# Finishing the last two attention blocks together, with the gate's transposes and logits made inside the attention stage

## What was changed

The first `ffn` keeps its gate weights, biases and turned biases (`ws`, `bs`, `b1T`) for the second, which no longer loads or makes them. The transposes, copies and logits of the second `ffn` move to the end of `attend`, the copies all on ScalarE. The next to last block is no longer finished by itself: its statistics are made in one go with those of the last block, its rows are normalised on ScalarE, the last block's projections are added in two halves, and the root's iteration has three rounds in place of four. The bias is added to `X` chunk by chunk under blocks 2 to 9 in place of by eight chunks under blocks 2 and 3. SyncE signals the end of the loading stage before it issues the loads of `X`, and that of the attention before the stores of the rows. In the last stage VectorE clears no semaphores.

```diff
+    def phase(self, final=False):
 
 
         self.last, self.handles, self.earlier = self.handles, [], dict(self.times)
+        if final:
+            self.last = []
         self.freed, self.sems = self.sems, self.ctx.enter_context(ExitStack())
         yield
...
+        ws, bs, b1T, lgT = (route[n] for n in ("ws", "bs", "b1T", "lgT"))
+        b1r = sb("b1_rows", [E * FC, P])
         b2 = sb("b2", [P, E, C])
...
-            sp.wait_ge(s["ws_padded"], START + 1)
-            sp.dma_start(ws[:, :, 0:E], w["ws"].rearrange("(k p) e -> p k e", p=P)).then_inc(ws_loaded, 16)
-
-            sp.dma_start(bs[:, :], w["bs"].rearrange("(o e) -> o e", o=1).to_broadcast([P, E])
-                         ).then_inc(w_small, 16)
-            sp.dma_start(b1r[:, :], w["b1"].rearrange("e (f p) -> (e f) p", p=P)).then_inc(w_small, 16)
+            if x_loaded is not None:
+                sp.wait_ge(s["ws_padded"], START + 1)
+                sp.dma_start(ws[:, :, 0:E], w["ws"].rearrange("(k p) e -> p k e", p=P)).then_inc(ws_loaded, 16)
+                sp.dma_start(bs[:, :], w["bs"].rearrange("(o e) -> o e", o=1).to_broadcast([P, E])
+                             ).then_inc(w_small, 16)
+                sp.dma_start(b1r[:, :], w["b1"].rearrange("e (f p) -> (e f) p", p=P)).then_inc(w_small, 16)
...
                 sp.wait_ge(rows_kept, 2 * 16 * NB)
-            sp.wait_ge(s["xn_turned"], START + KC * NB)
+            if x_loaded is not None:
+                sp.wait_ge(s["xn_turned"], START + KC * NB)
...
-            for part in range(PARTS):
-                turn_block(2 * part, 0)
-                turn_block(2 * part + 1, 1)
...
+            if x_loaded is not None:
+                for part in range(PARTS):
+                    turn_block(2 * part, 0)
+                    turn_block(2 * part + 1, 1)
...
+            else:
+                pe.wait_ge(w_small, START + 16)
 
...
-                for blk in range(1, NB, 2):
-                    if blk == NB - 1:
-                        bias_columns()
-                    for k in range(KC):
-                        dve.wait_ge(s["xn_turned"], START + KC * blk + k + 1)
-                        dve.wait_ge(s["xT_used"], START + max(blk - 3, 0))
-                        dve.tensor_copy(xT[:, blk % 4, k, :], turns[1][k][:, :]).then_inc(xT_copied[1], 1)
...
             sp.dma_start(raw[:, :], consts_dram[:, 0:NKEPT]).then_inc(loaded, 16)
+            core.end(sp, "sp")
             for blk in range(NB):
                 sp.dma_start(X[:, blk * CPB:(blk + 1) * CPB, :],
                              x_dram[blk * BLK:(blk + 1) * BLK, :].rearrange("(c p) d -> p c d", p=P)
                              ).then_inc(x_loaded[blk], 16)
...
                 load_group(sp, g, rows_loaded[g % 2])
-            for i in range(NB):
-                sp.wait_ge(s["rows_ready"], START + i + 1)
+            core.end(sp, "sp")
+            for i in (*range(NB - 2), NB - 1, NB - 2):
+                if i == NB - 2:
+                    sp.wait_ge(s["row_normalised"], START + CPB)
+                else:
+                    sp.wait_ge(s["rows_ready"], START + min(i + 1, NB - 1))
                 for dst, src in ((xn_dram, room), (out_dram, X)):
                     sp.dma_start(dst[i * BLK:(i + 1) * BLK, :].rearrange("(c p) d -> p c d", p=P),
                                  src[:, i * CPB:(i + 1) * CPB, :]).then_inc(rows_kept, 16)
-            core.end(sp, "sp")
...
+            def evacuate_late(i):
+                for k in range(KC):
+                    act.wait_ge(s["rows_turned"], START + KC * i + k + 1)
+                    act.wait_ge(s["xT_used"], START + max(i - 3, 0))
+                    act.copy(xT_late[:, i % 4, k, :], turns[i % 2][k][:, :]).then_inc(s["late_copied"], 1)
+
+            def copy_logits(half):
+                act.wait_ge(s["xT_used"], START + 4 * (half + 1))
+                return act.copy(lgT[:, half, :], lgTp[half][:, :])
+
+            for i in range(NB - 2):
+                evacuate_late(i)
+            copy_logits(0)
+            act.wait_ge(s["late_shift"], START + 1)
+            for c in range((NB - 2) * CPB, (NB - 1) * CPB):
+                act.activation(room[:, c, :], X[:, c, :], ACT.Identity, bias=shift[:, c:c + 1], scale=rs[:, c:c + 1]
+                               ).then_inc(s["row_normalised"], 1)
+            evacuate_late(NB - 2)
+            evacuate_late(NB - 1)
+            copy_logits(1).then_inc(s["late_copied"], 1)
+            act.wait_ge(s["late_copied"], START + KC * NB + 1)
             core.end(act, "act")
...
-            for n in hosted[NG * QB]:
-                project(n)
+
+            def turn_late(i):
+                if i == NB - 2:
+                    pe.wait_ge(s["row_normalised"], START + CPB)
+                else:
+                    pe.wait_ge(s["rows_ready"], START + min(i + 1, NB - 1))
+                pe.wait_ge(s["late_copied"], START + KC * max(i - 1, 0))
+                for k in range(KC):
+                    for c in range(CPB):
+                        m = pe.transpose(turns[i % 2][k][:, c * P:(c + 1) * P],
+                                         room[:, i * CPB + c, k * P:(k + 1) * P], ident[:, :])
+                    m.then_inc(s["rows_turned"], 1)
+
+            def logits_late(part):
+                pe.wait_ge(s["late_copied"], START + KC * 2 * (part + 1))
+                for k in range(KC):
+                    for i in (2 * part, 2 * part + 1):
+                        at = i % 4 * TILE
+                        m = pe.matmul(lgTp[i // 4][at:at + TILE, :], ws[:, k, :], xT_late[:, i % 4, k, :],
+                                      start=(k == 0), stop=(k == KC - 1))
+                        if k == KC - 1:
+                            m.then_inc(s["xT_used"], 1)
+
+            def project_late():
+                pe.wait_ge(s["added"], START + len(places))
+                pe.wait_ge(s["yo_ready"], START + NG // 2 * QB)
+                for c in range(CPB):
+                    m = pe.matmul(ps[6 + c // 2][:, c % 2 * C:(c % 2 + 1) * C], yo[:, QB - 1, c * P:(c + 1) * P],
+                                  wp[:, KC - 1, :], start=True, stop=True)
+                    if c % 2 == 1:
+                        m.then_inc(s["projected"], 1)
+
+            turn_late(0)
+            turn_late(1)
+            project_late()
+            for part in range(1, PARTS):
+                turn_late(2 * part)
+                turn_late(2 * part + 1)
+                logits_late(part - 1)
+            logits_late(PARTS - 1)
             core.end(pe, "pe")
...
-            def statistics(i):
-                a, b = i * CPB, (i + 1) * CPB
-                for c in range(a, b):
+            def moments(i):
+                for c in range(i * CPB, (i + 1) * CPB):
                     seq.mark(dve.bn_stats(st[:, c, :], X[:, c, :]))
+
+            def statistics(a, b):
                 seq.wait()
...
-                for _ in range(4):
+                for _ in range(3):
...
-                    if c == CPB - 1 and g % GPB == GPB - 1:
+                    if c == CPB - 1 and g % GPB == GPB - 1 and (g < NG - 1 or q < QB - 2):
+                        i = g // GPB * QB + q
                         dve.wait_ge(s["added"], START + n + 1)
-                        statistics(g // GPB * QB + q)
+                        moments(i)
+                        statistics(i * CPB, (i + 1) * CPB)
                         if g == NG - 1:
-                            normalise(g // GPB * QB + q)
+                            normalise(i)
 
             for blk in range(NG * QB):
                 additions(blk)
                 head_outputs(blk)
-                if blk in (2, 3):
-                    for a, b in QUARTERS[2 * (blk - 2):2 * (blk - 1)]:
+                if 1 < blk < 2 + NB:
+                    if blk == 2:
                         dve.wait_ge(x_again, START + 16 * PARTS)
-                        dve.tensor_tensor(X[:, a:b, :], X[:, a:b, :],
-                                          bias[:, :].unsqueeze(1).to_broadcast([P, b - a, C]), ALU.add
-                                          ).then_inc(s["biased"], 1)
-                    dve.wait_ge(s["biased"], START + 2 * (blk - 1))
+                    for c in range((blk - 2) * CPB, (blk - 1) * CPB):
+                        dve.tensor_tensor(X[:, c, :], X[:, c, :], bias[:, :], ALU.add).then_inc(s["biased"], 1)
+                    dve.wait_ge(s["biased"], START + CPB * (blk - 1))
                 if blk == (NG - 1) * QB:
                     dve.wait_ge(s["scored"], START + (NG - 1) * UNITS)
                     for i in range(NB // B * (B - 1)):
                         normalise(i)
-            additions(NG * QB)
+            dve.wait_ge(s["added"], START + len(places))
+            moments(NB - 2)
+            for half in range(2):
+                dve.wait_ge(s["projected"], START + len(places) + half + 1)
+                c = (NB - 1) * CPB + 2 * half
```

(102 more changed lines are left out.)

## The computation

```python
x = x + 0.5 * ffn(layernorm(x), Ws, bs, W1, b1, W2, b2)
x = x + attn(layernorm(x), W_qkv, b_qkv, W_proj, b_proj)      # rope, causal softmax, projection
x = x + 0.5 * ffn(layernorm(x), Ws, bs, W1, b1, W2, b2)

def ffn(x, Ws, bs, W1, b1, W2, b2):                            # E = 8 experts, k = N / E = 512
    route_prob = softmax(xf @ Ws + bs).T
    route_vals, routes = top_k(route_prob, k)                  # each expert takes its 512 best rows
    h = gelu(einsum('ekd,edf->ekf', xf[routes], W1) + b1)
    out = (einsum('ekf,efd->ekd', h, W2) + b2) * route_vals
    return zeros.at[routes].add(out)
```

## Where the time went without the edit

| what | value |
|---|---|
| median of three runs | 1356.04 us |
| profiled execution, own time | 1354.34 us |
| profiled execution, span | 1352.6 us |
| TensorE busy (matmul) | 1200.1 us, 89% |
| ScalarE busy | 874.2 us, 65% |
| VectorE busy | 675.0 us, 50% |
| GpSimd busy | 372.5 us, 28% |
| chain that ended last | PE 73%, DVE 12%, ACT 7%, issue 4%, DMA 3% |
| L1643, an addition into one 128x256 chunk of `X`, 64 times | 421 ns each |
| stretch 1031 to 1048 us | TensorE busy 4.13 us of 17, granted clock 0.50 |
| stretch 1048 to 1065 us | TensorE busy 16.90 us of 17, granted clock 0.88 |

### One profiled run, no edit

One profiled execution on the slowest core, in us unless ns is written; L12 is line 12 of the kernel. 1 busy time (PEld: TensorE's weight loads), 2 busy tenths in 40 slices (PEclk: granted clock), 3 DMA queues, 4 the chain that ended last, 5 costly groups with the idle time before them and its releaser, 6 DMA issues.

```text
span 1352.6 us, 20431 instructions
## 1 busy us (share of the span) xinstructions
PE 1200.1 (89%) x7704; PEld 677.3 (50%) x7704; DVE 675.0 (50%) x1542; ACT 874.2 (65%) x1164; POOL 372.5 (28%) x421
## 2 busy tenths in 40 slices
PE   2789999995679779999999999999994888999996
PEld 1336998994345423333333333333332435998995
DVE  5577777753578821211112332111345578777762
ACT  4503546552458779899999999899992302646642
POOL 0004566562100221312121212121300004466562
PEclk9757999998789979899999999999997758999998
DMA  7801444543444987707070707070302401445531
GB/s 235 310 1 42 115 129 115 132 78 82 141 149 168 189 233 161 95 1 92 4 96 1 95 1 95 1 95 1 126 32 93 157 0 32 125 103 136 136 73 22
DMA packets 81548, 131.69 MB, mean 97 GB/s; under 512 B 7208, under 2 KB 61192, under 8 KB 78088
## 3 DMA queue, kind: packets, MB, share of 16 engines
q1 hardware_dynamic: 68456, 110.36, 32.4%
q0 software_dynamic: 12992, 20.00, 8.6%
HBM read 88.06 MB, written 42.21 MB: 96 GB/s over the span
## 4 chain that ended last, share of the span: by engine, by line
PE 73%; DVE 12%; ACT 7%; issue 4%; DMA 3%; POOL 1%; SPq 1%; ACTq 0%; DVEq 0%; POOLq 0%
PE psum L1465 19%; PE psum L1449 13%; PE psum L662 9%; PE psum L663 9%; PE psum L664 9%; PE psum L1477 3%; DVE junk L767 3%; PE psum L1368 2%; ACT probs L1344 2%; PE psum L640 2%; DMA qk_dram<-qk_parts 2%; PE psum L608 1%; PE psum L655 1%; DVE hot L825 1%; ACT room L460 1%
## 5 line engine op out<-in xcount | busy, mean ns | idle before, releaser
L1344 ACT ACTIVATE probs<-psum 128x1024 f32<-128x1024 f32 (+3 forms) x640 | 512.9, 932 | 29.6 <-PE psum L1449 26.8
L1465 PE MATMUL psum<-probs,v_ones 128*32 128x512 f32 (+3 forms) x2560 | 304.6, 549 | 4.4 <-POOL probs L1254 2.5
L1449 PE MATMUL psum<-q_rows,k_rows 49*128 49x512 f32 (+3 forms) x1280 | 233.3, 433 | 12.9 <-ACT probs L1344 9.7
L1254 POOL TENSOR_SCALAR_AFFINE_SELECT probs<-probs 128x256 f32<-128x256 f32 x256 | 110.5, 438 | 458.1 <-ACT probs L1344 455.0
L1449 PEld LDWEIGHTS psum<-q_rows,k_rows 49*128 49x128 f32 x1280 | 107.6, 187 | 247.1 <-ACT probs L1344 223.0
L417 POOL DMA_INDIRECT xg<-xn_dram,idx x64 | 119.8, 1872 | 299.8 <-DVE idx L839 285.2
L498 ACT ACTIVATE hT<-psum,b1T 128x512 f32<-128x512 f32 x128 | 88.0, 689 | 158.5 <-PE psum L664 158.5
L1643 DVE TENSOR_TENSOR X<-X,psum 128x256 f32<-128x256 f32 x64 | 26.9, 421 | 275.3 <-PE psum L1477 275.1
L662 PE MATMUL psum<-weights_upper,hT_upper 128*128 128x256 f32 x512 | 146.2, 286 | 0.0
L663 PE MATMUL psum<-weights_rest,hT_upper 128*128 128x256 f32 x512 | 143.9, 281 | 0.0
L664 PE MATMUL psum<-weights_upper,hT_rest 128*128 128x256 f32 x512 | 143.1, 279 | 0.0
(11 more groups left out here) (197 smaller groups left out, 1579.4 us busy)
## 6 DMA issues: line engine op xcount, KB each, us to landing
room<-in_L_ffn_W_dram SPq DMA_DIRECT2D x32, 1024.0 KB, 5.7
qk_dram<-qk_parts SPq DMA_DIRECT2D x16, 1024.0 KB, 6.6
q_rows<-qk_dram SPq DMA_DIRECT2D x42, 256.0 KB
k_rows<-qk_dram SPq DMA_DIRECT2D x42, 256.0 KB
X<-in_L_attn_x_dram SPq DMA_DIRECT2D x8, 512.0 KB, 8.5
xn_dram<-room SPq DMA_DIRECT2D x4, 1024.0 KB, 4.3
x_dram<-X SPq DMA_DIRECT2D x1, 4096.0 KB, 17.2
X<-x_dram SPq DMA_DIRECT2D x8, 512.0 KB, 6.0
```

The costliest lines, as they stand in the source:

```text
L1254: pool.affine_select(blk, blk, [[0, 2], [1, P]], ALU.is_ge, 0.0, base=0, channel_multiplier=-1).then_inc(s["masked"], 1)
L1344: act.activation(pr_[:, n % RING_P, :, c0:BLK], src[:, n % RING_S, :, c0:BLK], ACT.Exp, scale=SCALE).then_inc(s["expd"], 1)
L1449: m = pe.matmul(ps[2 * (n % RING_S) + tl][:, c0:BLK], kr[g % 2][rows, pr, kt * P:(kt + 1) * P], qr[g % 2][rows, pr, q * BLK + c0:(q + 1) * ...
L1465: m = pe.matmul(ps[6 + blk % 2][32 * j:32 * j + 32, c0:BLK], va[:, b * TC + kt, (h0 + j) * VW - HS * (g % 2):(h0 + j) * VW - HS * (g % 2) ...
```

## On the chip

New time over old: 0.9829, so faster.

| | before | changed |
|---|---|---|
| median, first comparison (4 runs each) | 1356.24 us | 1331.47 us (1328.92 to 1334.37) |
| ratio, with its 95% interval | | 0.9829 [0.9807, 0.9851] |
| median, second comparison | 1352.96 us (11 runs) | 1330.67 us (6 runs), ratio 0.9839 [0.9808, 0.9869] |
| profiled execution, span | 1352.6 us | 1331.6 us |

What follows compares the result with a forecast made beforehand. The prediction placed the gain at the start and in the serial chain after TensorE's long attention loop. Its sum was 1356 - 4 (start) - 10.5 (seam), near 1341 us, range 1334 to 1347.

Steps and rivals of the forecast that it cites:

- the seam: Serial chain between attention and second ffn: second logits addition moves from 1065.55 to near 1055, a gain of 10.5 us.
- The start: Loading stage: with SyncE's signal ahead of its load issues, VectorE's first statistics begin near 8, not 12.82; 4 us gained.
- the first rows: At the start: the first blocks of the input should have landed when VectorE begins near 8 us.
- Taking the next to last block's work from ahead of the last output: At the attention's end: block 6's statistics and normalising leave VectorE; last output about 6 us forward, near 1027.7.
- The chain behind it: Behind the last output: joint statistics and shift end near 1036, block 6's normalising 1041, last logits copy 1047, b2 lands 1053.
- TensorE's clock: At the seam: TensorE kept busier, at a clock above 0.50, could add a microsecond or two, outside the sum.
- The wait for b2: New stage's first transposes wait for b2's load, issued only once ScalarE has ended: 4.9 us to landing, near 1053.
- The bias: Additions into X under the attention's short blocks: no gain in the sum, only a possible loss from 32 chunk additions.
- the strongest way to lose: 32 bias additions, 13.5 us together, delay outputs of blocks 4 to 9 and stall TensorE: 1355 us; doubted, same-time chance 0.05.
- the search: Behind the second logits addition: unchanged, and moves forward whole.

## Looking back

### Why the prediction was right in its direction and wrong in its size

The forecast was 1341 us, 15 below 1356; the kernel took 1331.47, 24.8 below, and 22.3 below in a second comparison. The main cause of the gain is the seam between the attention and the second `ffn`, 12.6 us of the 21.0 between the first two traces (11.3 in the second trace of the changed kernel). The start gave 4.3 us there, and adding the bias in narrow pieces, which the forecast counted as nothing, gave 4.1.

**The start: 4 us said, 4.3 to 4.5 measured in the first two traces; the size was right.** VectorE had waited for SyncE's end, which stood behind eight issues of loads. Its first statistics moved from 12.82 to 8.36 us, and the first gather by 4.3 us. One step of it missed: the first rows were said to have landed by then, and VectorE still waited 2.59 us for them. With SyncE's end put back alone, the changed kernel took 1337.14 us, 4 to 5 us more by the ratios. Over eight traces the first gather begins at 101.0 to 102.2 us where SyncE's end stands ahead of its loads and at 106.4 to 107.3 where it stands behind, 5.4 us apart on average, so the term is rather larger than the first two traces show.

**The seam: 10.5 us said, 12.6 measured in the first trace and 11.2 to 11.3 in three more; mechanism right, size low.** From the output before the last to the second addition of logits it is 67.1 us in both traces with the old seam, and 54.4, 55.8, 55.8 and 55.9 with the new one. Taking the next to last block's work from ahead of the last output was said to be 6 us and is 5.7: the last output follows the one before it after 27.24 us in place of 32.94. Done alone on the kernel before, the joint finishing (one set of statistics for the last two blocks, the next to last normalised on ScalarE, the last projections added in two halves) took it from 1353.33 to 1348.13 us. The chain behind it was said to take 25.3 us from the last projection's input to the landing of b2, the biases of the second layer, and took 22.9 in the first trace: the joint statistics and shift ended 7.7 us behind that input (8.3 said), block 6's normalising 12.1 (13.3 said), the last copy of logits 17.5 (19.3 said). The term missed most is TensorE's clock: the prediction allowed it "a microsecond or two" outside the sum. The eight passes of the last projection took 3.79 us when TensorE had idled 8.22 us before them, and 1.97 us when it had idled 0.53. It is the joint finishing that gave this back and not the moved transposes: in the kernel before with the joint finishing alone TensorE idled 2.43 us and the passes took 1.97, in the changed kernel without it TensorE idled 5.80 us and they took 3.71. The granted clock was 1.00 of full speed (2.4 GHz) over the 17 us from 1014 us of the changed kernel, and 0.50 (1.2 GHz) in the idle stretch from 1031 to 1048 us before. The rest of what the first trace won was luck: the 16 transposes of the last two blocks took 1.96 us at full clock in it, and 3.40 to 3.62 us in the three others with this seam, where the granted clock fell to half (0.53 over them in the second trace of the changed kernel). The wait for b2 was named and priced at 4.9 us; it is 4.8, and is now the longest wait of the chain at the seam.

**The bias: the step that failed.** The prediction put the additions of the bias at nothing in its sum and named their splitting as the strongest way to lose, 13.5 us if 32 of them held up the short blocks. In the changed kernel they held up nothing, and the stretch between the outputs of blocks 3 and 5, in which two wide ones had stood, fell from 22.8 to 18.7 us. The two wide ones after block 2 had no mask beside them, and from block 0 to 3 it is 59.5 us before and after. The prediction looked at VectorE's own backlog and not at who runs beside it. Two additions of 128x2048 took 4.78 us; GpSimd's masks beside them took 2.40 and 2.45 us in place of 0.41, TensorE waited 1.02 and 1.47 us for masks, and the granted clock fell to 0.91 and 0.74 over two stretches of 10 us, which is 7 us at the half clock. Narrow additions in the old places, under the same two blocks, took 6.15 us of VectorE in one piece, longer than before, and still the stretch was 18.96 us. The kernel took 1351.34 us against 1353.33, with an interval that reaches to no gain. The wide ones put into the changed kernel brought the stretch back to 22.61 us. So it is the width and not the load.

The Trainium skill, "SBUF — State Buffer", section "Who interferes with whom", says that a VectorE instruction with two inputs in SBUF contends with a GpSimd instruction that reads SBUF, and section "SBUF: two separate sides" of the same page that the one that starts first has the shared pair for the whole instruction. These traces agree: both inputs of the addition are in SBUF, and each of the two long masks ended 0.26 to 0.27 us after the addition beside which it had started. They agree on the inputs too: beside the 128x256 additions of the projections into `X`, whose second input is in PSUM, the 18 masks that overlapped only such a one, by over 0.2 us, in the kernel before took 0.41 us each, as masks with nothing beside them do. In one place the hold went further than one instruction: a mask that began while narrow additions of the bias ran without a gap (in the kernel before with narrow additions) took 1958 ns, through four more of them, and TensorE waited 0.36 us for a mask there. The first five masks of that place came in turn with the additions and took 0.52 us each; why this one did not is open.

**What is chance.** In the trace of before TensorE waits 1.94 us for ScalarE up to 843 us, with a half clock behind it, which made the stretch between the outputs of blocks 21 and 22 4.9 us longer than in the trace after. That stretch took 20.3 to 25.2 us in eight traces, without an order in it. The chain has gaps of 0.30, 0.39 and 0.64 us behind ScalarE's exponentials there that the profile puts down to nothing; the DMA engines were 0.77 busy from 838 to 842 us, where the first two gaps lie. What starts it was not tried. The kernel before scatters from 1346 to 1360 us, so part of the distance between 22 and 25 us can be this.

**What was left out of the sum.** Behind the seam the first trace lost 2.6 us, in part at TensorE's half clock in the first expert's products (eight of them in the chain behind 1117 us took 0.43 us or a little less each, in place of 0.23). A second trace of the same kernel had 287.2 us there, before 287.1, and the five others 286.9 to 287.4: the search did move forward whole, as the prediction said.

The three terms are 4.3 + 12.6 + 4.1 = 21.0 us, 6.5 more than the forecast 14.5: 4.1 from the bias, 2.1 from the seam, 0.3 from the start. That they add up to the distance of the two traces is luck: the other stretches lost 1.1 us, won 3.6 and lost 2.6, which cancels. The medians are 22.3 and 24.8 us apart, and the 1 to 4 us over the three terms are not put down to anything here.

### What to carry to other kernels

Before pricing a split of a long VectorE operation by its extra busy time, look at what GpSimd does beside it and who waits for that: here two of the four wide additions, on an engine busy half the time, cost TensorE 4 us. In a serial seam, shortening TensorE's idling can pay twice, once for itself and once for the clock that TensorE is granted when the chain comes back to it: the last projection took 1.97 us in place of 3.79. Parts of a seam need not add up, so measure each alone and on top of the others.

### What the runs showed of the hardware that was not expected

- A 128x256 mask on GpSimd takes 407 ns in the median and up to 2452 ns beside a VectorE addition of 128x2048 with both inputs in SBUF; beside such additions of 128x256 it took 0.52 us on average (five in 2.60 us), once 1958 ns, and beside additions of 128x256 with one input in PSUM 0.41 us.
- The same eight passes of fp32 matmul took 3.79 us behind 8.22 us of idling, 3.71 behind 5.80, 1.97 behind 2.43 and 1.97 behind 0.53.
- The same 16 transposes took 1.96 us in one trace of the changed kernel and 3.62 us in another, behind the same wait of 2.68 us for ScalarE, at a granted clock of 1.00 and 0.53.
